# Adding the experts' rows to x2 in memory with an accumulating scatter

**Trace summary.** How to read it: one execution, slowest core, us unless ns; L and a number is a source line. 1 busy time by engine, 2 the same in 40 slices (tenths; PEclk the granted TensorE clock), 3 DMA queues, 4 the chain that set the end, 5 groups by cost and what they waited for, 6 DMA issues and landing times.

```text
span 389.6 us, 7345 instructions
## 1 busy us (share of the span) xinstructions
PE 265.2 (68%) x2586; PEld 140.8 (36%) x2586; DVE 234.3 (60%) x595; ACT 174.1 (45%) x262; POOL 152.8 (39%) x298
## 2 busy tenths in 40 slices
PE   5700678898798998969897989875873301999100
PEld 3400423343334543334344334442332201899100
DVE  1402976967889988694888766668347420132173
ACT  2201037766456667826676667642450000634015
POOL 1320024334334455242237467222723542045374
PEclk9665559999798999985999599975585555899755
DMA  6697942205255430461041161221100103311252
GB/s 144 171 328 253 266 110 69 53 3 191 82 165 186 143 111 18 165 206 58 11 131 56 37 205 41 103 70 30 44 23 14 41 18 107 114 41 35 75 192 90
DMA packets 38001, 40.93 MB, mean 105 GB/s; under 512 B 7027, under 2 KB 30676, under 8 KB 37930
## 3 DMA queue, kind: packets, MB, share of 16 engines
q1 hardware_dynamic: 35566, 34.86, 30.2%
q0 software_dynamic: 2400, 5.60, 4.4%
HBM read 22.44 MB, written 18.35 MB: 105 GB/s over the span
## 4 chain that ended last, share of the span: by engine, by line
PE 39%; DVE 27%; issue 13%; ACT 6%; DMA 5%; POOL 4%; SPq 4%; POOLq 0%; ACTq 0%; DVEq 0%
PE p_slot L525 16%; PE p_out L525 10%; PE p_misc L525 6%; DVE negmax_s L973 3%; ACT probs L760 3%; DVE negmax_s L975 2%; POOL slots_d L1133 2%; PE p_misc L638 2%; DMA bv_row<-in_bv 1%; DVE negmax_s L978 1%; DVE negmax_x L984 1%; DVE x L842 1%; SPq L442 1%; PE p_misc L645 1%; DVE negmax_s L976 1%
## 5 line engine op out<-in xcount | busy, mean ns | idle before, releaser
L760 ACT ACTIVATE probs<-p_slot 128x1024 f32<-128x1024 f32 x80 | 79.7, 1026 | 27.3 <-PE p_slot L525 26.4
L1097 POOL TENSOR_SCALAR_AFFINE_SELECT probs<-probs 128x512 f32<-128x512 f32 (+1 forms) x80 | 45.5, 572 | 54.6 <-ACT probs L760 54.0
L525 PE MATMUL p_slot<-stack_k,stack_q 51*128 51x512 bf16 (+3 forms) x256 | 37.9, 333 | 27.4 <-issue 22.0
L525 PE MATMUL p_out<-probs,v_s 128*9 128x256 f32 (+3 forms) x512 | 47.9, 472 | 1.0 <-ACT probs L760 0.4
L1133 POOL DMA_INDIRECT slots_d<-pay,slot x32 | 31.7, 989 | 32.8 <-DVE slot L936 18.2
L973 DVE TENSOR_REDUCE negmax_s<-p_slot 128x2 f32<-128x1024 f32 x32 | 38.7, 1220 | 7.6 <-PE p_slot L525 7.5
L767 ACT ACTIVATE probs_x<-p_slot 77x1024 f32<-77x1024 f32 x32 | 32.0, 1019 | 17.5 <-PE p_slot L525 17.3
L525 PE MATMUL p_slot<-stack_q,stack_k 54*128 54x512 bf16 (+3 forms) x256 | 34.4, 331 | 6.9 <-ACT probs L760 2.3
L975 DVE TENSOR_REDUCE negmax_s<-p_slot 128x2 f32<-128x768 f32 x32 | 30.5, 954 | 6.5 <-PE p_slot L525 6.0
L525 PEld LDWEIGHTS p_slot<-stack_k,stack_q 51*128 51x128 bf16 x256 | 13.5, 98 | 47.7 <-issue 34.3
L984 DVE TENSOR_REDUCE negmax_x<-p_slot 128x8 f32<-128x616 f32 x32 | 24.9, 792 | 5.5 <-PE p_slot L525 5.4
(11 more groups left out here) (185 smaller groups left out, 466.2 us busy)
## 6 DMA issues: line engine op xcount, KB each, us to landing
stack_q<-q_stack_d SPq DMA_DIRECT2D x32, 96.0 KB, 2.6
stack_k<-k_stack_d SPq DMA_DIRECT2D x32, 96.0 KB, 2.7
y_d<-zeros POOLq DMA_DIRECT2D x4, 512.0 KB, 11.0
stack_q<-in_w SPq DMA_DIRECT2D x8, 256.0 KB, 2.7
stack_k<-in_w SPq DMA_DIRECT2D x8, 256.0 KB, 3.0
probs_x<-y_d SPq DMA_DIRECT2D x8, 256.0 KB, 4.6
q_stack_d<-qk_parts SPq DMA_DIRECT2D x4, 384.0 KB, 4.2
k_stack_d<-qk_parts SPq DMA_DIRECT2D x4, 384.0 KB, 4.6
```

Source lines behind the costliest of these rows:

```text
L525: return nc.tensor.matmul(dst, lhs, rhs, start=start, stop=stop)
L760: nc.scalar.activation(probs["s"][:, n % 2, f], pair(ev)[:], ACT.Exp).then_inc(emptying(ev), 1)
L1097: g_.affine_select(out=view, in_=view, compare_op=ALU.is_ge, fill=0.0, base=0, pattern=pattern, channel_multiplier=-1).then_inc(masked, 1)
```

**Starting point.**

| what | value |
|---|---|
| median of 3 runs | 390.79 us |
| the profiled execution's own time | 391.31 us |
| its span | 389.6 us |
| busy PE / DVE / ACT / POOL | 68% / 60% / 45% / 39% |
| mean granted clock of TensorE | 0.788 of full speed |
| POOL addition of two y rows (L1154), mean of 4 | 1.26 us |
| DVE addition of x2 (L1051), mean of 4 | 0.69 us |
| DVE bn_stats (L1054), 4 per batch, mean | 0.28 us |
| DVE bn_aggr (L1058), 4 per batch, mean | 0.16 us |
| DVE shift (L1061), mean of 4 | 0.67 us |
| POOL power (L1147), mean of 4 | 1.33 us |
| loads of y_d (8 of 256 KB), median to landing | 4.6 us |

**Reference program.**

```python
x = _layernorm(x + attn(x)); x = _layernorm(x + xattn(x, ctx))      # the second is x2
probs = softmax(xf @ Wg); vals, idx = top_k(probs, 2)
w = vals / (sum(vals) + 1e-09)
for k in range(2):                      # the first 256 tokens of an expert in each choice's order are kept
    oh = one_hot(idx[:, k], E)
    pos = cumsum(oh, axis=0) - 1 + counts
    keep = (oh == 1) & (pos < CAPACITY); counts += sum(keep)
    combine += w[:, k] * keep
for e in range(E):
    out += combine[:, e] * (gelu(xf @ W1[e] + b1[e]) @ W2[e] + b2[e])
x = _layernorm(x2 + out)
```

**Patch.** y_d and its clearing go. x2_d is extended by 2048 spare rows. The slots' index is now the token's own row (no longer one row per choice), and an empty slot's index is replaced by a spare row of its own (the minimum of the two). The experts' scatter adds into x2_d with `compute_op=ALU.add`; each expert's two scatters wait until all scatters of the experts before have landed, since an expert's rows are distinct but two experts may hold the same token. The final part loads x2_d once, after all scatters, and goes straight to bn_stats; the additions on GpSimd and VectorE are gone.

```diff
--- before.py
+++ after.py
@@ -41,7 +41,7 @@
 HALF = P // 2
 ROWS = {"s": NR + 3, "x": NR}
 MAX_ROW = ROWS
-CLEARS = 6
+CLEARS = 2
 
 FILLS = {"s": 5, "x": 2}
 
@@ -197,9 +197,9 @@
         k_d = dram("k_stack_d", (B, H, NR, S), BF16)
         xq_d = dram("xq_stack_d", (B, H, NR, S), BF16)
         xk_d = dram("xk_stack_d", (H, NR, B * C), BF16)
-        x2_d = dram("x2_d", (B * S, D))
+
+        x2_d = dram("x2_d", (B * S + E * CAP, D))
         slots_d = dram("slots_d", (E * CAP, ROW))
-        y_d = dram("y_d", (2 * B * S, D))
 
         ident = sb("ident", [P, P])
         identb = sb("identb", [P, P], BF16)
@@ -236,7 +236,7 @@
         o_t = {k: sb(f"o_t_{k}", [P, S]) for k in "sx"}
 
         ctx_t = sb("ctx_t", [P, B * C])
-        zeros = sb("zeros", [P, D])
+        spare_row = sb("spare_row", [P, E, 2])
         first_used = sb("first_used", [P, E])
         xq = sb("xq", [P, S])
         xq_parts = sb("xq_parts", [P, 3, S], BF16)
@@ -288,10 +288,7 @@
         h_t = flat[:, 4128:4128 + 2 * NC * CAP].rearrange("p (i c s) -> p i c s", i=2, c=NC)
         yb = flat[:, 6176:6176 + 2 * 2 * D].rearrange("p (i t d) -> p i t d", i=2, t=2)
         ys = flat[:, 6688:6688 + E * 2 * D].rearrange("p (e t d) -> p e t d", e=E, t=2)
-        free_x = probs["x"][:].rearrange("p a f u c -> p (a f u c)")
         fin0 = sxq[0][:].bitcast(F32).rearrange("p j s -> p (j s)").rearrange("p (b t d) -> p b t d", b=B, t=NT)
-        fin1, fin2 = [free_x[:, B * S * i:B * S * (i + 1)].rearrange("p (b t d) -> p b t d", b=B, t=NT) for i in range(2)]
-
         slots = [ctx.enter_context(nc.psum_tensor(f"p_slot{i}", [P, 2, S], F32)) for i in range(3)]
         p_out = ctx.enter_context(nc.psum_tensor("p_out", [P, S], F32))
         p_misc = ctx.enter_context(nc.psum_tensor("p_misc", [P, S], F32))
@@ -325,7 +322,7 @@
 
         route_step, route_exp = sem("route_step"), sem("route_exp")
         pay_copied = sem("pay_copied")
-        x2_out, x2_in = [sem(f"x2_out{i}") for i in range(2)], sem("x2_in")
+        x2_out = [sem(f"x2_out{i}") for i in range(2)]
         cleared = sem("cleared")
         sent = [sem(f"sent{i}") for i in range(2)]
         slots_in = [sem(f"slots_in{k}") for k in range(NG)]
@@ -336,7 +333,6 @@
         y_step = sem("y_step")
         y_sent = sem("y_sent")
         fin_in = [sem(f"fin_in{b}") for b in range(B)]
-        fin_added = sem("fin_added")
         fin_step, fin_pow = sem("fin_step"), sem("fin_pow")
         fin_ready, fin_out = sem("fin_ready"), sem("fin_out")
 
@@ -347,7 +343,7 @@
         HOT_STEP = 16
         PICK_STEP = 19
         ROUTE_STEPS = 31
-        FIN_STEPS = 4
+        FIN_STEPS = 3
         STORES = 16 * 2 * len(RUNS)
         SENDS = 16 * 2 * NT
         CONSTS = ((wx[:], a["wx_t"]), (ctx_t[:], a["ctx_t"]), (b_col[:], a["b_col"]), (identb[:], a["c_identb"]),
@@ -355,7 +351,7 @@
                   (bv_row[:], a["bv"].partition_broadcast(P)))
         LATER_CONSTS = ((ident[:], a["c_ident"]), (w_o[:], a["w_o_t"]), (bo_row[:], a["bo"].partition_broadcast(P)),
                         (w_gate[:], a["w_gate"]), (before_t[:], a["c_before"]), (e_const[:], a["c_expert"]),
-                        (row_id[:], a["c_row"]), (empty[:], a["c_empty"].partition_broadcast(P)))
+                        (row_id[:], a["c_row"]), (spare_row[:], a["c_spare"]), (empty[:], a["c_empty"].partition_broadcast(P)))
 
         def pair(ev):
 
@@ -505,18 +501,13 @@
                 sp.dma_start(xs[:, 2 * k:2 * k + 2].rearrange("p e t c -> p e (t c)"),
                              slots_d[2 * k * CAP:2 * (k + 1) * CAP, :].rearrange("(e p t) c -> p e (t c)", p=P, t=2)).then_inc(slots_in[k], 16)
 
-            rows = lambda t, k, b: t[(k * B + b) * S:(k * B + b + 1) * S, :].rearrange("(p t) d -> p t d", p=P)
-            for i in range(2):
-                sp.wait_ge(x2_out[i], 16 * (B // 2))
-            for b in range(B):
-                sp.dma_start(fin0[:, b], rows(x2_d, 0, b)).then_inc(x2_in, 16)
+            rows = lambda t, b: t[b * S:(b + 1) * S, :].rearrange("(p t) d -> p t d", p=P)
             sp.wait_ge(y_sent, 32 * E)
             for b in range(B):
-                for k in range(2):
-                    sp.dma_start((fin1, fin2)[k][:, b], rows(y_d, k, b)).then_inc(fin_in[b], 16)
+                sp.dma_start(fin0[:, b], rows(x2_d, b)).then_inc(fin_in[b], 16)
             for b in range(B):
                 sp.wait_ge(fin_ready, b + 1)
-                sp.dma_start(rows(out, 0, b), fin0[:, b]).then_inc(fin_out, 16)
+                sp.dma_start(rows(out, b), fin0[:, b]).then_inc(fin_out, 16)
             sp.wait_ge(fin_out, 16 * B)
 
         @block.tensor
@@ -820,7 +811,6 @@
         def _(dve):
             nc.vector.memset(ones[:], 1.0).then_inc(zeros_set, 1)
             nc.vector.memset(p_out[:], 0.0).then_inc(zeros_set, 1)
-            nc.vector.memset(zeros[:], 0.0).then_inc(zeros_set, 1)
 
             def spread(k, b):
 
@@ -1039,25 +1029,22 @@
                 dve.wait_ge(xs_filled, e + 1)
                 nc.vector.tensor_copy(xs_t[:, e, :], slots[2][:, e % 2, 0:CAP]).then_inc(xs_taken, 1)
                 if e % 2 == 0:
-                    nc.vector.tensor_copy(yrow[:, e:e + 2, :], xs[:, e:e + 2, :, D + 1])
+                    nc.vector.tensor_tensor(yrow[:, e:e + 2, :], xs[:, e:e + 2, :, D + 1], spare_row[:, e:e + 2, :], ALU.min)
                 if e >= 2:
                     weigh(e - 2)
             weigh(E - 2)
             weigh(E - 1)
 
-            dve.wait_ge(x2_in, 16 * B)
             for b in range(B):
-                dve.wait_ge(fin_added, b + 1)
-                nc.vector.tensor_tensor(fin0[:, b], fin0[:, b], fin1[:, b], ALU.add).then_inc(fin_step, 1)
-                dve.wait_ge(fin_step, FIN_STEPS * b + 1)
+                dve.wait_ge(fin_in[b], 16)
                 for t in range(NT):
                     last = nc.vector.bn_stats(fin_stats[:, b, t, :], fin0[:, b, t, :])
                 last.then_inc(fin_step, 1)
-                dve.wait_ge(fin_step, FIN_STEPS * b + 2)
+                dve.wait_ge(fin_step, FIN_STEPS * b + 1)
                 for t in range(NT):
                     last = nc.vector.bn_aggr(fin_mv[:, b, t, :], fin_stats[:, b, t, :])
                 last.then_inc(fin_step, 1)
-                dve.wait_ge(fin_step, FIN_STEPS * b + 3)
+                dve.wait_ge(fin_step, FIN_STEPS * b + 2)
                 nc.vector.tensor_scalar(fin_shift[:, b], fin_mv[:, b, :, 0], -1.0, None, ALU.mult)
                 nc.vector.tensor_scalar(fin_rstd[:, b], fin_mv[:, b, :, 1], EPS, None, ALU.add).then_inc(fin_step, 1)
 
@@ -1099,11 +1086,8 @@
                 if kind == "clr":
                     k = ev[1]
                     pool.wait_ge(later_in, 16 * len(LATER_CONSTS))
-                    pool.wait_ge(zeros_set, 3)
-                    dst, src = (slots_d, empty) if k < 2 else (y_d, zeros)
-                    n, part = (2, k) if k < 2 else (CLEARS - 2, k - 2)
-                    dst = dst.rearrange("(n t p) c -> n p t c", n=n, p=P)[part]
-                    pool.dma_start(dst, src[:].unsqueeze(1).broadcast_to(list(dst.shape))).then_inc(cleared, 16)
+                    dst = slots_d.rearrange("(n t p) c -> n p t c", n=CLEARS, p=P)[k]
+                    pool.dma_start(dst, empty[:].unsqueeze(1).broadcast_to(list(dst.shape))).then_inc(cleared, 16)
                 if kind in ("srt", "xrt"):
                     k, b = kind[0], ev[1]
                     pool.wait_ge(ln_step[k], LN_STEPS * (b + 1))
@@ -1134,12 +1118,17 @@
                                           pay[:, i, choice, t, :], None, bounds_check=E * CAP - 1,
                                           oob_is_err=False).then_inc(sent[i], 16)
 
+
+
+            for i in range(2):
+                pool.wait_ge(x2_out[i], 16 * (B // 2))
             for e in range(E):
                 pool.wait_ge(y_step, 2 * (e + 1))
+                if e:
+                    pool.wait_ge(y_sent, 32 * e)
                 for t in range(2):
-                    g_.indirect_dma_start(y_d, bass.IndirectOffsetOnAxis(ap=yrow[:, e, t:t + 1], axis=0),
-                                          ys[:, e, t, :], None, bounds_check=2 * B * S - 1,
-                                          oob_is_err=False).then_inc(y_sent, 16)
+                    g_.indirect_dma_start(x2_d, bass.IndirectOffsetOnAxis(ap=yrow[:, e, t:t + 1], axis=0),
+                                          ys[:, e, t, :], None, compute_op=ALU.add).then_inc(y_sent, 16)
 
             def last_root(b):
 
@@ -1149,12 +1138,7 @@
                 g_.tensor_tensor(fin_shift[:, b], fin_shift[:, b], fin_rstd[:, b], ALU.mult).then_inc(fin_pow, 1)
 
             for b in range(B):
-
-                pool.wait_ge(fin_in[b], 32)
-                g_.tensor_tensor(fin1[:, b], fin1[:, b], fin2[:, b], ALU.add).then_inc(fin_added, 1)
-                if b:
-                    last_root(b - 1)
-            last_root(B - 1)
+                last_root(b)
 
 
 def _constants():
```

(5 more changed lines are left out.)

**Predicted.** The prediction took the DMA engines to bind the start and a serial chain of scatter, load, LayerNorm and store the tail: 390.8 - 5.5 - 5.8 + 7.3 = 386.8 us, 8 in 10 between 379 and 396.

**Effect.** Slower: a run takes 1.4% more time than it did.

The changed kernel took 397.56 us (median of 4 runs, 396.26 to 398.91), the kernel before 390.95 us beside it. The ratio is 1.0139, 95% interval 1.0087 to 1.019: slower, by 1.4%. The profiled execution was the fastest of the four, 396.26 us with a span of 394.5 us, 4.9 us over the span before.

The account below looks back on a forecast made before the run.

Parts of the forecast that it names:

- Start: Kernel start: clearing y_d lies in front of the stores TensorE waits for; removing it takes off 5.5 us.
- End: Tail after the last expert: shorter batch intervals, a quicker first batch and half of the loads gone, 5.8 us off.
- The three intervals between batches: In the tail: without both additions a batch follows after about 1.9 us, not 3.12; each interval shrinks by 1.2 us.
- the first batch: In the tail: the first batch saves 1.26 + 0.69 us; half of the loads go as well.
- Scatter: Experts' scatters: each pair waits for the previous pair to land, and accumulation reads its destination; together 7.3 us added.
- a turn of 3.6 us: Experts' scatters: issues 1.28 us apart plus 2.25 us landing make a cycle of at least 3.6 us, about the experts' pace.
- 0.8 us for the addition: Experts' scatters: reading the destination estimated at 0.8 us more per pair, without a row, 6.4 us over eight.
- the way to the other side: Experts' scatters: accumulating is 2 us dearer per pair, eight serial cycles 16.9 us longer, 396 us; slower had chance 0.25.

**Why the prediction was wrong, and what the cause is.**

**The main cause: eight adding scatters in series.** Adding in memory made each expert's scatter both dearer and dependent on the one before. With both, the stretch from the first scatter to the last landing took 46.1 us instead of 27.9 us, 18.2 us more, which is more than the 13.1 us won at the start and the end. To tell the two apart, kernels were timed in which the scatter overwrites instead of adding, in which the waits are gone, or both. Medians in us (the change, with both suspects, was timed in another session, where before took 390.95 us; the other three beside 391.57 us):

| | plain scatter | adding scatter |
|---|---|---|
| no wait between experts | 378.82 | 382.82 |
| wait between experts | 383.86 | 397.56 |

The adding DMA alone costs 4.0 us, the wait alone 5.0 us, both together 18.7 us. The profiled stretch from the first scatter to the last landing says the same: 27.7 us with neither, 31.0 with the adding DMA alone, 33.2 with the wait alone, 46.1 with both. Neither alone pushes the scatter far past TensorE's 3.73 us per expert: 4.23 us per turn with the wait alone, 3.70 us with the dearer DMA alone. Together they make 5.86 us, and the excess is paid in every turn.

Two other differences do not explain this. The kernels without waits write a table for each expert, but a scatter lands after the same time with a table for each and with one table: 3.3 us adding, 2.2 us plain. The change also writes the empty slots' rows, which the kernel before dropped, but so does the plain scatter, and it lands in 2.23 us, against 2.25 us before.

**Step by step.**

- *Start: the clearing of the table is on the path, 5.5 us saved.* Right. TensorE's first long wait ended 5.6 us earlier, and with only the clearing put back it ended 5.5 us later again and the kernel took 402.7 us. The clearing's share of the engines (6.2 us of engine time) was a usable measure; the engines were busy 93% of the stretch from 20 to 40 us. The cut from 6.2 to 5.5 us had no row behind it, so that it came out to a tenth is luck.
- *End: no additions, half the loads, 5.8 us saved.* Right in kind, too small: 7.5 us. The three intervals between batches gave about what was put down for them, 3.3 us instead of 3.6, but partly by luck. Before, only two of them were 3.09 us and the last was 1.81 us. After, a batch does not take 1.9 us behind VectorE: VectorE needs 1.5 us, and ScalarE, which works without a wait, sets 1.57 us (rows below). The surplus lies elsewhere: the first batch reaches ScalarE 5.6 us after the last landing instead of 9.2, 3.5 us saved where about 2.2 us was put down. Of these 3.5 us, 2.1 are the two additions, 0.8 the load, and 0.6 VectorE's shift and GpSimd's power, which took 0.41 and 1.46 us before and 0.17 and 1.05 us after. The last 0.7 us lie behind ScalarE's last start.
- *Scatter: a turn of 3.6 us and 0.8 us for the addition, 7.3 us added in all.* This is the step that failed, by its size: that the eight turns would stand in series was right. The turn was 5.86 us, not 4.4, and 18.2 us were added. Two parts of it were mis-sized:
  - The addition costs 1.6 us per turn, not 0.8. The turn fell from 5.86 to 4.23 us when it alone was taken out. It comes as 0.58 us at each of the two issues (1.54 instead of 0.96 us, for DMAs of the same rows) and some 0.46 us between the end of the issue and the landing (3.27 - 1.54 against 2.23 - 0.96). I had thought only of the destination's read. Over eight turns the missing 0.8 us makes about 6.5 us.
  - GpSimd needs 0.69 us from the landing that it waits for to the next issue, where it needs 0.30 us between issues without a wait. The turn of 3.6 us left 0.07 us for it. Seven of them: about 4.3 us. 6.5 + 4.3 = 10.8 us is, but for 0.1 us, the difference between 7.3 and 18.2 us.

The rows of ScalarE for the end, the first and the last of four batches before, and all four after (start us, us, line and operation, idle before):

```profile
376.88 1.65 ACT L815 ACTIVATE stack_xq<-stack_xq,fin_shift,fin_rstd 128x128 f32<-128x128 f32 x4 [17.91 <-POOL fin_shift L1149]
...
384.87 1.65 ACT L815 ACTIVATE stack_xq<-stack_xq,fin_shift,fin_rstd 128x128 f32<-128x128 f32 x4 [0.16 <-POOL fin_shift L1149]
```

```profile
385.77 6.26 ACT L806 ACTIVATE stack_xq<-stack_xq,fin_shift,fin_rstd 128x128 f32<-128x128 f32 x16 [32.29 <-POOL fin_shift L1138]
```

The second part of the failed step, GpSimd's restart, could have been read from the kernel before. Its timeline shows the weighing that releases GpSimd, and the issue that follows:

```profile
356.86 0.48 DVE L854 TENSOR_SCALAR probs<-probs 128x128 f32<-128x128 f32 x2
...
358.12 0.97 POOL L1140 DMA_INDIRECT y_d<-probs,yrow  x1 [1.49 <-DVE probs L854]
```

The weighing ends at 357.34 us and the issue begins at 358.12: 0.78 us of restart after a wait. There it cost little, since the last four scatters were issued behind each other, 0.30 us apart, and so it stood on the way to the last landing only once; in the change it is paid in every turn but the first.

The first part, the price of the addition, could not be read, as no DMA before the change added anything. The DMA queue that carries the scatters shows one thing that differs (packets, MB, share of 16 engines). After the change, from 330 us on:

```profile
q0 software_dynamic: 2304, 1.05, 18.6%
```

and with the plain scatter and the same waits:

```profile
q0 software_dynamic: 512, 1.05, 6.2%
```

The same 1.05 MB in 16 scatters went as 144 packets each instead of 32, and the engines' time for them rose from 6.2% of 52 us (3.2 us) to 18.6% of 64 us (12 us). More packets for the same bytes go with longer issues; that the packets' making is what takes GpSimd longer is my reading and was not tested by itself.

The prediction did name a dearer scatter as the way to the other side: 2 us more per pair and 396 us. Against the 3.6 us turn the real surplus was 2.3 us, of which the adding DMA made 1.6 and the restart, which that rival did not have, 0.6. Slower was given a chance of 1 in 4, and the range ended at this rival's own time, though no row bore on its price. A term of unknown price that is multiplied by eight needs a wider range than that.

The waits themselves are no luxury. The Trainium skill, "DMA: Bandwidth & Descriptors", section "Rules for kernel authors", says that an accumulating DMA reads its destination and writes it later with nothing holding the bytes in between, and that one has to wait for the earlier DMA's semaphore. No run here shows this; adding without waits was only run with a table for each expert.

**What stays open.** The median of the change lies 1.3 us above its profiled run, so 4.9 us of the 6.6 us between the medians are traced and the rest is not. The middle of the kernel, from the end of the long wait to the first expert scatter, which no edit touches, took 299.4 to 302.7 us in the six profiles. In the slower ones the granted clock was at times lower. Here is a stretch of 50 us that begins 200 us after the end of the long wait (us, busy of PE, PEld, DVE, ACT and POOL with counts, granted clock, DMA share, GB/s), first with the plain scatter and waits, where the middle took 299.4 us:

```profile
234.75:284.75 50.00, 39.70 (x280) 18.49 (x278) 29.51 (x113) 24.88 (x39) 18.54 (x39) 0.73 0.18 55
```

and with the adding scatter and no waits, where it took 301.9 us:

```profile
234.01:284.01 50.00, 41.63 (x267) 20.32 (x268) 27.20 (x101) 23.91 (x37) 18.46 (x38) 0.64 0.18 55
```

0.73 and 0.64 are means of stretches at 2.4 and 1.2 GHz. Why the mix differs wasn't settled. The change itself had 0.68 in this stretch and a middle of 299.8 us. With the clearing put back the middle was longest (302.7 us) and this stretch had 0.73; there the 100 us ahead of it had 0.86, and 0.90 in the change. So the two stretches shown are no full account. A difference of 2 or 3 us between two of these kernels is therefore not proof of anything; the 13.7 and 14.7 us between the change and the two kernels with one suspect gone are far above it.

**What to carry to other kernels.**

Moving an addition into the DMA trades parallel stores for a chain of read-modify-writes: before doing it, write down one full turn of that chain (issue, gap, issue, landing, restart after the wait) and compare it with the pace of the engine that feeds it. Below that pace a turn is nearly free (3.70 us against 3.73 us cost 3.3 us over all eight experts, half of it at the last scatter alone); above it, the excess is paid by every turn. Clearing and other bulk DMAs at the start of a kernel are worth removing where the DMA engines are full and the first products wait for a round trip through memory: here that alone gave 5 us.

**What the runs showed of the hardware.**

- An indirect scatter of 128 rows of 512 bytes that adds takes GpSimd 1.54 us to issue and lands 3.3 us after its issue began; the same scatter without the addition takes 0.96 and 2.23 us.
- The adding scatter landed 3.3 us after its issue began (median of 14) also when GpSimd issued the next one 1.84 us after it, before it had landed.
- The adding scatter went as 144 packets, the plain one as 32, for the same 65.5 KB.
- From a landed DMA to the next indirect issue that waits for it, GpSimd let 0.69 us pass; between two issues without a wait 0.30 us.
